# Last pass: f16 halves of the normalised rows made in SBUF and transposed by DMA, expert activations transposed one tile ahead

**Profile.** How to read it: one execution, slowest core, us unless ns; L and a number is a source line. 1 busy time by engine, 2 the same in 40 slices (tenths; PEclk the granted TensorE clock), 3 DMA queues, 4 the chain that set the end, 5 groups by cost and what they waited for, 6 DMA issues and landing times. The chain is left out here.

```text
span 1135.6 us, 23910 instructions
## 1 busy us (share of the span) xinstructions
PE 1028.7 (91%) x6213; PEld 582.3 (51%) x6213; DVE 876.1 (77%) x2367; ACT 620.7 (55%) x1289; POOL 552.8 (49%) x983
## 2 busy tenths in 40 slices
PE   4199999999999999995999966899999999999983
PEld 3055555555555555552444433466666666666651
DVE  4579889898898988884445427458989988998987
ACT  2255444455454445543455523577777777777762
POOL 4033332333333333332444431368878887887893
PEclk9599999999999999997999988899999999999998
DMA  3245555555555555543988883213333333333112
GB/s 85 57 172 182 178 181 185 177 186 187 184 176 185 179 178 188 187 148 120 233 235 236 229 160 112 84 57 103 105 103 111 105 110 104 111 111 102 67 63 88
DMA packets 105451, 163.69 MB, mean 144 GB/s; under 512 B 23626, under 2 KB 28793, under 8 KB 105393
## 3 DMA queue, kind: packets, MB, share of 16 engines
q1 hardware_dynamic: 94704, 152.49, 41.8%
q0 software_dynamic: 5120, 10.50, 4.4%
q10 hardware_dynamic: 5568, 0.02, 0.3%
HBM read 75.41 MB, written 87.47 MB: 143 GB/s over the span
## 5 line engine op out<-in xcount | busy, mean ns | idle before, releaser
L747 PE MATMUL ap_h<-w_hi,a_xT 128*128 128x512 f16 x632 | 189.3, 381 | 1.1 <-ACT a_xT L712 1.1
L769 PE MATMUL ap_qk<-w_hi,a_xT 128*128 128x512 f16 x632 | 188.0, 379 | 0.0
L722 ACT ACTIVATE qT_hi<-ap_q 128x256 f32 (+1 forms) x79 | 30.3, 383 | 185.7 <-PE ap_q L781 185.7
L524 POOL TENSOR_TENSOR a_q<-a_q,a_total 128x256 f32<-128x256 f32 x79 | 48.4, 613 | 167.0 <-DVE a_total L625 167.0
L747 PE MATMUL ap_h<-w_lo,a_xT 128*128 128x512 f16 x316 | 120.4, 381 | 0.0
L769 PE MATMUL ap_qk<-w_lo,a_xT 128*128 128x512 f16 x316 | 119.8, 379 | 0.0
L1470 PE MATMUL cp_z<-k_logits 128*128 128x264 f16 x948 | 119.5, 276 | 0.0
L1501 PE MATMUL cp_o<-k_logits 128*128 128x512 f16 x474 | 115.2, 379 | 0.0
L1449 PE MATMUL cp_a<-k_logits,qT_hi 128*128 128x512 f16 x316 | 107.9, 385 | 7.2 <-PEq L1119 7.2
L1743 POOL TENSOR_TENSOR k_logits<-k_logits 128x512 f32<-128x512 f32 x79 | 108.4, 1373 | 1.6 <-ACT c_x L1590 1.5
L999 PE MATMUL bp_g<-b_x,b_k_hi 128*128 128x512 f16 (+1 forms) x316 | 95.9, 385 | 11.3 <-DVE b_k_lo L920 11.3
(11 more groups left out here) (264 smaller groups left out, 2509.0 us busy)
## 6 DMA issues: line engine op xcount, KB each, us to landing
a_x<-in_x SPq DMA_DIRECT2D x78, 256.0 KB, 2.8
x_table<-a_x SPq DMA_DIRECT2D x78, 256.0 KB, 3.0
h_table<-a_h SPq DMA_DIRECT2D x78, 256.0 KB, 2.1
y_table<-a_x SPq DMA_DIRECT2D x78, 256.0 KB, 2.0
b_x<-x_table SPq DMA_DIRECT2D x78, 256.0 KB, 3.9
c_y<-y_table SPq DMA_DIRECT2D x78, 256.0 KB, 2.7
out_x<-k_logits SPq DMA_DIRECT2D x78, 256.0 KB, 2.0
k_logits<-in_L_mix_W_in SPq DMA_DIRECT2D x2, 1024.0 KB, 7.0
```

The lines of the kernel that those rows point to most:

```text
L747: last = nc.tensor.matmul(ps_h[:, b, :], xT[:, b, half, k * P:(k + 1) * P], ws[:, k, D:2 * D], start=(k == 0 and n == 0), stop=(k == KD - ...
L769: last = nc.tensor.matmul(ps_qk[:, b, :], xT[:, b, half, k * P:(k + 1) * P], ws[:, k, 0:D], start=(k == 0 and n == 0), stop=(k == KD - 1 a ...
```

**Old kernel.**

| | before |
|---|---|
| median of 3 runs | 1136.02 us (1135.9 to 1136.36) |
| profiled execution | 1137.46 us, its span 1135.6 us |
| busy over the span | PE 91%, PEld 51%, DVE 77%, ACT 55%, POOL 49% |
| granted TensorE clock, mean | 0.966 of full speed |
| load of a tile in the last pass (256 KB), issue to landing | 2.7 us |
| store of a tile in the last pass (256 KB), issue to landing | 2.0 us |
| DMA engines busy, last pass | about a third |

**Reference program.**

```python
x1 = x + gnn(layernorm(x)) + attention(layernorm(x))
xn = layernorm(layernorm(x1), ln_g, ln_b)
logits = xn @ Wg                                   # 512 -> 8
top_p, top_i = top_k(softmax(logits), 2)
conf = top_p / top_p.sum(-1)
h = gelu(einsum('bsd,edh->bseh', xn, W1) + b1)     # 512 -> 8 x 32
o = einsum('bseh,ehd->bsed', h, W2) + b2           # 8 x 32 -> 8 x 512
combined = sum over the two chosen experts of conf * o
out = x1 + layernorm(layernorm(x1) + combined, out_g, out_b)
```

**Patch.** ScalarE makes the high f16 half of `x2` in SBUF, straight from `x2`, and VectorE the low half; both go to one buffer `x16`, two slots deep. SyncE then issues one DMA transpose per tile, 128 partitions by 1024 f16, from `x16` to `xT` (two slots), and `first_layer` waits for its landing. The four TensorE transposes of a tile, and the PSUM bank `ps_x` that they filled, are gone. The split and the transpose are done for tile + 2 where the old ones were for tile + 1. The transposes of the expert activations and their split move from tile - 5 to tile - 4, and on TensorE from ahead of `first_layer` to behind it. The orders of the stages on VectorE and ScalarE change. `hT_lo` moves out of the arena, whose start is rounded up for alignment.

```diff
--- before.py
+++ after.py
@@ -1353,16 +1353,16 @@
     with ExitStack() as st:
         m = Mem(nc, st, keep.lasting)
         a = Arena(nc, st, keep.lasting, keep.k)
-        a.at = f.kept
+        a.at = -(-f.kept // 8) * 8
         X, Y, R, H, G = 16, Y_SLOTS, 2, 8, GROUP
         yb, y_in = f.y, f.y_in
+        xT = a.sb("c_xT", [P, R, 2, D], F16)
         x1 = a.sb("c_x1", [P, X, D])
         hb = a.sb("c_h", [P, H, HC])
         ob = a.sb("c_o", [P, R, D])
-        xT_hi = a.sb("c_xT_hi", [P, R, D], F16)
-        xT_lo = a.sb("c_xT_lo", [P, R, D], F16)
+        x16 = a.sb("c_x16", [P, R, 2, D], F16)
         hT_hi = a.sb("c_hT_hi", [P, R, HC], F16)
-        hT_lo = a.sb("c_hT_lo", [P, R, HC], F16)
+        hT_lo = m.sb("c_hT_lo", [P, R, HC], F16)
         x2 = m.sb("c_x2", [P, X, D])
         square = a.sb("c_square", [P, 2, D], F16)
         conf3 = [a.sb(f"c_conf3_{r}", [P, G, 4, EXPERTS], F16) for r in range(R)]
@@ -1391,15 +1391,15 @@
         conf = a.sb("c_conf", [P, G, EXPERTS])
         hconf = a.sb("c_hconf", [P, X, EXPERTS])
         ps_a = m.ps("cp_a", [P, R, D])
-        ps_x = m.ps("cp_x", [P, D])
         ps_z = m.ps("cp_z", [P, D])
         ps_h = m.ps("cp_h", [P, D])
         ps_c = m.ps("cp_c", [P, 2 * D], F16)
         ps_o = m.ps("cp_o", [P, R, D])
 
         out_done = m.sems("c_out", R)
+        xT_in = m.sems("c_xT_in", R)
         names = ("a_ps", "x1_ok", "ssq1_ok", "base1_ok", "rs1_ok", "shift1_ok", "ratio_ok", "o_scale_ok",
-                 "x2_ok", "xT_ps", "xT_hi_ok", "xT_lo_ok", "z_ps", "gelu_ok", "best_ok", "best_at_ok",
+                 "x2_ok", "x2_hi_ok", "x2_lo_ok", "z_ps", "gelu_ok", "best_ok", "best_at_ok",
                  "gap_ok", "shared_ok", "tanh_ok", "share_ok", "picked_ok", "conf_ok", "hconf_ok", "conf_hi_ok",
                  "conf3_ok", "confT_ps", "confT_ok", "h_ok", "hT_ps", "hT_hi_ok", "hT_lo_ok", "o_ps", "t_ok",
                  "ssq2_ok", "var2_ok", "mean2_ok", "rs2_ok", "gained_ok", "offset_ok", "o_ok", "pad_ok")
@@ -1427,13 +1427,23 @@
                     sp.dma_start(yb[0:r, t.slot(Y), :], y_table[bass.ds(t.n * P, r), :]
                                  ).then_inc(y_in[t.slot(Y)], 16)
 
+                def transpose(t):
+                    b = t.slot(R)
+                    sp.wait_ge(sem["x2_lo_ok"], t.n + 1)
+                    stand_alone(sp)
+                    if t.base >= R:
+                        sp.wait_ge(sem["z_ps"], t.n + 1 - R)
+                    stand_alone(sp)
+                    sp.dma_start_transpose(xT[:, b].rearrange("p a (k n) -> p (a k) n", k=KD),
+                                           x16[:, b].rearrange("p a n -> p (a n)")).then_inc(xT_in[b], 16)
+
                 def store(t):
                     r = t.rows()
                     sp.wait_ge(sem["o_ok"], t.n + 1)
                     sp.dma_start(out[bass.ds(t.n * P, r), :], ob[0:r, t.slot(R), :]
                                  ).then_inc(out_done[t.slot(R)], 16)
 
-                over_tiles(sp, X, [(9, load), (-10, store)])
+                over_tiles(sp, X, [(9, load), (-10, store), (2, transpose)])
                 for q in range(R):
                     sp.wait_ge(out_done[q], 16 * len(range(q, TILES, R)))
 
@@ -1450,24 +1460,15 @@
                                                     start=(c == 0 and n == 0), stop=(c == 1 and n == 2))
                     last.then_inc(sem["a_ps"], 1)
 
-                def x2_transposes(t):
-                    pe.wait_ge(sem["x2_ok"], t.n + 1)
-                    if t.base >= 1:
-                        pe.wait_ge(sem["xT_lo_ok"], t.n)
-                    for k in range(KD):
-                        last = nc.tensor.transpose(ps_x[:, k * P:(k + 1) * P],
-                                                   x2[:, t.slot(X), k * P:(k + 1) * P], keep.ident[:])
-                    last.then_inc(sem["xT_ps"], 1)
-
                 def first_layer(t):
                     b = t.slot(R)
-                    pe.wait_ge(sem["xT_lo_ok"], t.n + 1)
+                    pe.wait_ge(xT_in[b], 16 * (t.uses(R) + 1))
                     if t.base >= 1:
                         pe.wait_ge(sem["best_at_ok"], t.n)
                     nc.tensor.matmul(ps_z[:, 0:ZC], f.ones[:], f.zb16[:], start=True, stop=False)
                     for k in range(KD):
-                        for n, (xs, ws) in enumerate(((xT_hi, f.w1_hi), (xT_lo, f.w1_hi), (xT_hi, f.w1_lo))):
-                            last = nc.tensor.matmul(ps_z[:, 0:ZC], xs[:, b, k * P:(k + 1) * P], ws[:, k, :],
+                        for n, (half, ws) in enumerate(((0, f.w1_hi), (1, f.w1_hi), (0, f.w1_lo))):
+                            last = nc.tensor.matmul(ps_z[:, 0:ZC], xT[:, b, half, k * P:(k + 1) * P], ws[:, k, :],
                                                     start=False, stop=(k == KD - 1 and n == 2))
                     last.then_inc(sem["z_ps"], 1)
 
@@ -1502,7 +1503,7 @@
                                                     start=False, stop=(c == 1 and n == 2))
                     last.then_inc(sem["o_ps"], 1)
 
-                over_tiles(pe, X, [(-5, h_transposes), (0, first_layer), (1, x2_transposes), (-5, second_layer),
+                over_tiles(pe, X, [(0, first_layer), (-4, h_transposes), (-5, second_layer),
                                    (7, attention)])
 
             @block.vector
@@ -1519,9 +1520,9 @@
 
                 def low_x2(t):
                     b = t.slot(R)
-                    dve.wait_ge(sem["xT_hi_ok"], t.n + 1)
-                    nc.vector.tensor_tensor(xT_lo[:, b, :], ps_x[:], xT_hi[:, b, :], ALU.subtract
-                                            ).then_inc(sem["xT_lo_ok"], 1)
+                    dve.wait_ge(sem["x2_hi_ok"], t.n + 1)
+                    nc.vector.tensor_tensor(x16[:, b, 1, :], x2[:, t.slot(X), :], x16[:, b, 0, :], ALU.subtract
+                                            ).then_inc(sem["x2_lo_ok"], 1)
 
                 def best_two(t):
                     q = t.slot(X)
@@ -1578,9 +1579,8 @@
                     nc.vector.scalar_tensor_tensor(ob[:, b, :], x2[:, q, :], rs2[:, q:q + 1], x1[:, q, :],
                                                    ALU.mult, ALU.add).then_inc(sem["o_ok"], 1)
 
-                over_tiles(dve, X, [(-10, gain), (-5, low_h), (-10, finish), (6, add_attention), (0, best_two),
-                                    (1, low_x2), (0, best_places), (-5, add_experts),
-                                    (0, pick)])
+                over_tiles(dve, X, [(-10, gain), (-10, finish), (6, add_attention), (2, low_x2), (-4, low_h),
+                                    (0, best_two), (-5, add_experts), (0, best_places), (0, pick)])
 
             @block.scalar
             def _(act):
@@ -1608,10 +1608,11 @@
 
                 def high_x2(t):
                     b = t.slot(R)
-                    act.wait_ge(sem["xT_ps"], t.n + 1)
+                    act.wait_ge(sem["x2_ok"], t.n + 1)
                     if t.base >= R:
-                        act.wait_ge(sem["z_ps"], t.n + 1 - R)
-                    nc.scalar.activation(xT_hi[:, b, :], ps_x[:], ACT.Copy).then_inc(sem["xT_hi_ok"], 1)
+                        act.wait_ge(xT_in[b], 16 * t.uses(R))
+                    nc.scalar.activation(x16[:, b, 0, :], x2[:, t.slot(X), :], ACT.Copy
+                                         ).then_inc(sem["x2_hi_ok"], 1)
 
                 def gelu(t):
                     act.wait_ge(sem["z_ps"], t.n + 1)
@@ -1639,8 +1640,8 @@
                         act.wait_ge(sem["o_ps"], t.n + 1 - R)
                     nc.scalar.activation(hT_hi[:, b, :], ps_h[:, 0:HC], ACT.Copy).then_inc(sem["hT_hi_ok"], 1)
 
-                over_tiles(act, X, [(-5, high_h), (-6, square2), (0, gelu), (1, high_x2), (6, square1), (0, tanh),
-                                    (2, norm1)])
+                over_tiles(act, X, [(2, norm1), (2, high_x2), (-6, square2), (-4, high_h), (0, gelu), (6, square1),
+                                    (0, tanh)])
 
             @block.gpsimd
             def _(pool):
```

**Estimate beforehand.** The prediction took a chain through first layer, second layer, adding experts and search to bound each tile at 4.65 us, saving 20 us over about 75 tiles: 1136 - 20 + 2 (first transfer) = 1118 us, range 1106 to 1170.

**After the run.** Change in run time: +12.0%.

| | before | after |
|---|---|---|
| median | 1136.19 us (1135.9 to 1136.82, 4 runs) | 1272.08 us (1271.04 to 1272.96, 4 runs) |
| span of the profiled execution | 1135.6 us | 1270.9 us |
| mean granted TensorE clock | 0.966 | 0.919 |

The ratio is 1.120, 95% interval 1.118 to 1.1215: 136 us slower. The first two passes are the same code, and the last begins at the same place; the whole difference lies in the last pass.

The account below looks back on a forecast made before the run.

Parts of the forecast that it names:

- TensorE alone paced the last pass: Steady last pass before the change: TensorE busy 99.95 of 100 us, 4.92 us per tile, 4.48 without its four transposes.
- 4.65 us for every tile, from one ring: Last pass: first layer, transposes, second layer, landing, adding, search make about 4.6 us; 4.65 with friction, 0.27 less per tile.
- VectorE looks for the places only after adding the experts: VectorE's new order, last pass: 0.83 us of adding, then 0.25 us of search, before the next first layer can start.
- The bad case: DMA transpose takes 10 us or more: a tile 5.95 us, kernel about 1217 us; chance of any slower result 0.35.
- "No relief" on VectorE's low half: VectorE's low half stays one pass over 512 columns, 687 ns before, now with both inputs in SBUF; no relief expected.

**Why the prediction was wrong.**

It said 1118 us, for 18 us gained, and 1106 to 1170 as the range; measured were 1272.08 us. The main cause is an order of stages, not the transfer: the change lets two stages of TensorE run one step too early for the work that GpSimd does once per group of four tiles. TensorE's idle time before the expert transposes and the confidence transpose rose from 3.9 to 102.6 us over the last pass (66.0 and 36.6 us, of which 96.1 end at GpSimd), and its matmuls then ran on at a granted clock of 0.86 to 0.88 (900 to 1200 us) instead of 1.00.

- **That TensorE alone paced the last pass and that the transposes cost 0.44 us per tile** was right. What they leave free is 35 us over 79 tiles.
- **The step that failed: 4.65 us for every tile, from one ring.** The prediction followed the new order through one ring (first layer, second layer, adding the experts, looking for the places of the two best experts) that closes in every tile, and took 4.65 us for all. It left out the work that closes once in four tiles. From the fourth tile's places to the group's confidences ready, GpSimd and ScalarE need 3.7 us in both kernels. In the kernel before a whole step lay between, and the transpose came 2.2 us after they were ready; at tile - 4 only a first layer of 1.46 us lies between, and TensorE stood up to 2.4 us. Likewise GpSimd weighs the activations of a tile in the same step in which they are now transposed, behind the `rstd1` work (the scale and shift of the first layernorm) of a group; there TensorE stood up to 4.8 us. Putting the expert activations back to tile - 5 and to their old places in the orders, all else as changed, gave 1221.28 us, 51 us back. In another pair of runs that differ in it (DMA transposes, late `norm1`; VectorE's search for the places moves too) it cost 119 us, 1298.64 against 1179.29. In the kernel before, with TensorE's transposes, it cost 188 us, part of which is a wait that I built in.
- **That VectorE looks for the places only after adding the experts** the prediction saw, and priced as a delay of the next first layer. TensorE waited only 10.4 us for that in the whole pass. The same delay, some 0.9 us, also falls into the slack of the once-a-group work; what it costs there was not measured by itself.
- **The reordering of ScalarE** the prediction did not look at. `norm1` at the head of its order waits for the group's `rstd1` work; in the kernel before that move alone gave 1206.86 us, 70 us more, with ScalarE idle 4.4 us per group. In the changed kernel it hides behind the first cause: with `norm1` and the split late and the shift kept, the kernel took 1298.64 us, more than the changed one. So the 136 us have no unique split. Along one way they are 41 us for DMA transposes with expert activations at tile - 5 and `norm1` behind gelu (1179.29), 42 us more with `norm1` at the head (1221.28, in which the places of the low half and of the search differ too), 51 us more with the shift.
- **The bad case** was named wrongly: a transfer of 10 us or more. It lands in 3.1 us (3.0 to 3.7). The range was too narrow above, since it was drawn around the transfer's price alone and gave the order of stages no chance to do harm.
- **"No relief" on VectorE's low half** was too mild. With both inputs in SBUF it had a mean of 1105 ns instead of 687 in the kernel with DMA transposes, expert activations at tile - 5 and `norm1` behind gelu. There the final pass (`finish`) grew from 757 to 899 ns between 900 and 1060 us, while the gain step fell from 1034 to 922 ns. In all VectorE was busy some 4.85 us per tile (142.97 us for 29.5 tiles) against 4.44 before. In the changed kernel the low half had a mean of 898 ns, median 686. VectorE had only 4.92 - 4.43 = 0.49 us per tile to spare, and 0.41 us of it goes there: its own work alone is then more than the 4.65 us of the forecast. But a tile took 5.4 us in that kernel, so this is not the whole of its 41 us. TensorE's waits ended at VectorE, and `norm1` still stood 1.7 us per group. Another kernel with DMA transposes, in which the low half had a median of 682 ns, lost 36 us as well, with TensorE waiting 44.8 us for the transfer itself. What DMA transposes cost in the best order is open.
- **That the clock would stay at full speed** was silently assumed. It fell where TensorE stood for long, and that cost another 65 us of matmul time.

The Trainium skill ("SBUF — State Buffer", sections Terms and Who interferes with whom) says that VectorE and GpSimd arbitrate for one SBUF port pair, which is held for the whole instruction while the loser is blocked, and that a VectorE instruction with two SBUF inputs contends with a GpSimd instruction that reads SBUF. By that rule the low half loses time only where it reads SBUF twice and GpSimd is already at work, and the trace agrees: 1.51 us behind the start of a GpSimd pass, 0.69 us with none under way, and 0.693 us at most with an input in PSUM.

**What to carry to other kernels.**

In a pipeline of stages at fixed offsets, a move by one tile is free only if the rarest event still fits: follow the chain that closes once per group, not only the one that closes in every tile, and count the steps between its last input and its first user. Look at the lists of the engines that the change does not touch as well: here `weigh` stayed where it was, and its user moved into the same step. When work leaves the fullest engine, ask what the next one has to spare (here 0.49 us per tile) and what the moved work costs there beside its new neighbours. A long wait on TensorE cost twice here, once in standing (105 us) and again in slower matmuls behind it (65 us).

**What the runs showed of the hardware.**

- A DMA transpose of 128 partitions by 1024 f16 (256 KB), SBUF to SBUF, issued from SyncE once a tile: 1.24 us on the queue, 3.1 us from issue to landing, against 2.0 and 2.8 us for a plain store and load of the same size. It moves in small packets: the first hardware queue has 178128 packets instead of 94704, 1056 more per tile, some 248 bytes each (20.72 MB more in all). The DMA share rose from 0.33 to 0.44 between 900 and 1000 us, at 6.9 us per tile, and to 0.54 to 0.57 in two kernels at 5.3 and 5.4 us.
- VectorE's pass over 512 columns with two SBUF inputs took 0.68 us with no GpSimd pass under way and up to 1.79 us beside GpSimd; with one input in PSUM 0.67 to 0.69 us in all 79 tiles. A GpSimd instruction of 0.19 us took 0.68 us when that pass of VectorE had begun just before it.
- TensorE at the lower level after a wait of 2 to 4 us: six matmuls of 512 columns in 2.56 us instead of 1.29. In the two kernels where TensorE stood for short whiles in every tile the granted clock was 1.00 all the same between 900 and 1060 us; none of their stops there was longer than 1.3 us. With one stop of some 2.4 us per group (`norm1` moved alone) it was 0.93.
